# Contexts' keys and values, modulation and state-free output placed between the steps of a recurrent scan, with a new order of loads around it

### What is the reference?

```python
def _L1_xattn_ref(builder_state, base_state, input_ids, program_probs, A, Bmat, Cmat, W_in, b_in, W_qkv, b_qkv, W_o, b_o, W_prog, b_prog, g1, beta1, g2, beta2):
    ...
    x = _layernorm(builder_state, g1, beta1)
    base_n = _layernorm(base_state, g1, beta1)
    x = residual + _mha(x, base_n, W_qkv, b_qkv, W_o, b_o)
    residual = x
    xn = _layernorm(x, g2, beta2)
    U = (xn @ W_in.T + b_in) @ Bmat

    def step(s, u_t):
        s = jax.nn.silu(s @ A.T) + u_t
        return (s, s)
    _, states = jax.lax.scan(step, jnp.zeros((builder_state.shape[0], S), U.dtype), U.transpose(1, 0, 2))
    ssm_out = jnp.einsum('tbs,sh->bth', states, Cmat)
    x = residual + ssm_out
    mod = program_probs.mean(axis=1) @ W_prog.T + b_prog
    return x + mod[:, None, :]

def _L2_xattn_ref(encoded, decoded, ...):
    def _attn(q_in, kv_in, resid, wq, bq, wk, bk, wv, bv, g, be, scale_by_seq, apply_triu):
        q = _heads(q_in @ wq + bq)
        k = _heads(kv_in @ wk + bk)
        v = _heads(kv_in @ wv + bv)
        qk = jnp.einsum('bhqd,bhkd->bhqk', q, k)
        ...
        a = jax.nn.softmax(qk, axis=-1)
        ...
        z = jnp.einsum('bhqk,bhkd->bhqd', a, v)
        ...
    x = _attn(decoded, decoded, decoded, sa_wq, ..., apply_triu=True)
    x = _attn(x, encoded, x, ca_wq, ..., apply_triu=False)
    y = jax.nn.relu(x @ ffn_w1 + ffn_b1) @ ffn_w2 + ffn_b2
    return _ln(y + x, ffn_g, ffn_b)

x = _L0_xattn_ref(x, ctx_1024, ...)                # self-attention with ALiBi, cross-attention, gated feed-forward
x = _L1_xattn_ref(x, ctx_1024, ..., ctxb_2048x64, ...)
x = _L2_xattn_ref(ctx_1024, x, ...)
x = _L3_xattn_ref(x, ctx_1024, mask_BxS2_bf1, ...)  # cross-attention with RMS norms and a mask
```

### Which lines change?

The projections of keys and values of units 8 to 11, with the normalised context of 10 and 11, the modulation row, the mask flag, and the part of the scan's output that needs no state (modulation and the inputs' own term through Cmat) are cut into 53 pieces. One piece takes the place of the filler matmul at every fourth step of the scan; the other steps keep their filler. VectorE takes these results out of PSUM. Behind the scan, the state's term goes through Cmat straight into the transposed layout and is added to what the pieces left there; the token-major output (ssm) follows later. Keys of units 6 and 7 get their own buffers, are sent part by part, and unit 6's are issued by ScalarE's queue. A Silu and an Exp on one column stand ahead of the scan and behind it, and ten fillers stand ahead of its first step. At the start, the input loads move behind the first query and key loads, the context's statistics move behind group 1's drain, and the second bfloat16 part of SA0's queries and of SA0's and SA2's keys is made by a maximum of the value with itself, not by a copy.

```diff
-WARM_UP = (8, 3, 2, 1)
+WARM_UP = (14, 3, 2, 1)
+FIRST_BURST = 10
+IN_SCAN = [("maskprep",), ("mod1",), ("mod2",), ("flag",), ("pre", 0), ("preT", 0), ("pre", 1), ("preT", 1)] + \
+          [x for u in (8, 9) for x in (("kproj", u), ("ksplit", u), ("kload", u), ("vproj", u))] + \
+          [("cnorm", 10), ("cT", 10), ("kproj", 10), ("ksplit", 10), ("kload", 10), ("vproj", 10),
+           ("cnorm", 11), ("cT", 11), ("kproj", 11), ("ksplit", 11), ("vproj", 11)]
+PIECES = {"mod1": 2, "mod2": 2, "flag": 1, "pre": 2, "preT": 2, "kproj": 4, "vproj": 4, "cT": 4}
+PIECE_AT = {6 + 4 * n: x for n, x in enumerate((item, i) for item in IN_SCAN for i in range(PIECES.get(item[0], 0)))}
+assert max(PIECE_AT) < T - 8
...
-    line([("inputs",)], ("kload", 1))
-    line([("qproj", 1)], ("ksplit", 0))
-    line([("oproj", 0)], ("inputs",))
-    line([("ctxstats",)], ("inputs",))
-    line([("glu", 2, 0)], ("inputs",))
+    line([("inputs", 0)], ("qload", 0))
+    line([("inputs", 1)], ("kload", 0))
+    line([("qproj", 1)], ("shift", 0))
+    line([("kproj", 1)], ("shift", 0))
+    line([("ctxstats",)], ("drain", 1))
+    line([("qload", 1)], ("inputs", 0))
+    line([("oproj", 0)], ("inputs", 0), ("inputs", 1))
+    line([("kproj", 2)], ("inputs", 0))
+    line([("ctxstats",)], ("inputs", 1))
+    line([("glu", 2, 0)], ("inputs", 1))
...
-    order = [0, 1, 2, 3, 4, 5, 8, 9, 6, 7, 10, 11]
-    source = {6: [("xT", 0)], 7: [("xT", 1)], 4: [("cT", 4)], 5: [("cT", 5)], 10: [("cT", 10)], 11: [("cT", 11)]}
+    order = [0, 1, 2, 3, 4, 5, 6, 7]
+    source = {6: [("xT", 0)], 7: [("xT", 1)], 4: [("cT", 4)], 5: [("cT", 5)]}
     for i, u in enumerate(order):
         line([("kproj", u), *([] if UNITS[u][0] in (SA0, SA2) else [("krest", u)]), ("ksplit", u), ("kload", u)], *source.get(u, []), *([("ksplit", order[i - 1])] if i else []))
         line([("vproj", u)], *source.get(u, []))
     line([("kload", 5)], last_values(0))
-    for b in range(B):
-        line([("kload", 2 * CA2 + b)], last_values(2 * CA0 + b))
-        line([("vproj", 2 * SA2 + b)], ("mod1",))
-        line([("vproj", 2 * CA2 + b)], last_values(2 * CA0 + b))
-        line([("vproj", 2 * CA3 + b)], ("flag",))
-    line([("kload", 10)], ("maskprep",))
-    line([("kload", 11)], ("maskprep",), last_values(7))
-    contexts = [4, 5, 10, 11]
+    line([("kload", 11)], ("scan",), last_values(7))
+    contexts = [4, 5]
...
-    line([("scan",)], ("uproj", 4), ("uproj", 5), ("finish", last_group(5)), ("mod2",), ("vproj", 9), ("kload", 9))
+    line([("scan",)], ("uproj", 4), ("uproj", 5), ("finish", last_group(5)), ("vproj", 5), ("kload", 5), last_values(1))
     for b in range(B):
-        line([("ssm", b), ("xT", b), ("qproj", 2 * SA2 + b), ("qsplit", 2 * SA2 + b), ("qload", 2 * SA2 + b)], ("scan",))
-    line([("cnorm", 10)], ("scan",))
+        line([("xT", b), ("qproj", 2 * SA2 + b), ("qsplit", 2 * SA2 + b), ("qload", 2 * SA2 + b)], ("scan",))
+        line([("ssm", b)], ("xT", b), ("shift", GROUP_AT[(6, 0)]))
+        line([("zadd", 2 * SA2 + b)], ("ssm", b))
+    line([("kproj", 6)], ("xT", 1))
+    line([("vproj", 6)], ("scores", GROUP_AT[(6, 0)], 3))
+    for kind in ("qproj", "kproj", "vproj"):
+        line([(kind, 7)], ("shift", GROUP_AT[(6, 0)]))
...
+        kp_self = [w_sb[:, at:at + PARTS * T // 2].bitcast(BF16).rearrange("p (n t) -> p n t", n=PARTS) for at in (W_COLS["q1"][0], W_COLS["w3"][0])]
+        spare = sb("spare", [128, 1])
...
+                if item == ("inputs", 0):
+                    sp.dma_start(ctxT_sb[:, :, :], ctx_t).then_inc(in_ctx, 16)
+                    sp.dma_start(w_sb[:, W_FIRST:W_NEXT], w[:, W_FIRST:W_NEXT]).then_inc(in_next, 16)
+                    for b in range(B):
+                        sp.dma_start(X[b][:, :, :], x_tok[b]).then_inc(in_next, 16)
...
+                elif item == ("kload", 7):
+                    sp.wait_ge(late_cleared, 2)
+                    for part in range(PARTS):
+                        if part < 2:
+                            sp.wait_ge(k_parts[1], 2 + part + 1)
+                        else:
+                            sp.wait_ge(keys_split, KSPLITS.index(7) + 1)
+                        for n in range(TERMS):
+                            if K_TERM[n] == part:
+                                sp.dma_start(k_term(7, n).rearrange("p (h t) -> p h t", t=T), key_parts(7)[:, part, :]).then_inc(k_landed[7], 16)
...
+            def piece(key, i):
+                kind, last = key[0], None
+                dst = claim(pe, key) if i == 0 else ring[BANK[key][0]]
+                if kind == "mod1":
+                    for kt in range(4):
+                        last = nc.tensor.matmul(dst[0:P_PROG, i:i + 1], probs_sb[:, i, kt, :], inv_col[:, :], start=(kt == 0), stop=(kt == 3))
+                elif kind == "mod2":
+                    if i == 0:
+                        taken(pe, ("mod1",))
+                    to = dst[0:1, i * 128:(i + 1) * 128]
+                    nc.tensor.matmul(to, ones_row[:, 0:1], row_sb[:, ROW["bprog"], :], start=True, stop=False)
+                    last = nc.tensor.matmul(to, pmean[:, i:i + 1], W("prog", P_PROG), start=False, stop=True)
+                elif kind == "flag":
+                    pe.wait_ge(mask_done, 2)
+                    last = nc.tensor.matmul(dst[:, 0:B], ones_row[:, :], flag_row[:, :], start=True, stop=True)
+                elif kind == "pre":
+                    b = key[1]
+                    taken(pe, ("mod2",))
+                    to = dst[:, i * 128:(i + 1) * 128]
+                    nc.tensor.matmul(to, ones_row[:, :], modrow[:, b, :], start=True, stop=False)
+                    last = nc.tensor.matmul(to, UT[:, i * 128:(i + 1) * 128, b], W("cmat", S_STATE), start=False, stop=True)
+                elif kind == "preT":
+                    taken(pe, ("pre", key[1]))
+                    last = nc.tensor.transpose(dst[:, i * 128:(i + 1) * 128], X[key[1]][:, i, :], id_sb[:, :])
+                elif kind == "cT":
+                    pe.wait_ge(cn_done, CNORMS.index(key[1]) + 1)
+                    last = nc.tensor.transpose(dst[:, i * 128:(i + 1) * 128], cn[:, i, :], id_sb[:, :])
+                elif kind == "kproj":
+                    layer, src = UNITS[key[1]][0], key_source(pe, key[1])
+                    last = nc.tensor.matmul(dst[:, i * 128:(i + 1) * 128], W(f"k{layer}"), src[:, i * 128:(i + 1) * 128], start=True, stop=True)
+                elif kind == "vproj":
+                    layer, src = UNITS[key[1]][0], key_source(pe, key[1])
+                    to = dst[:, i * 128:(i + 1) * 128]
+                    if layer != CA3:
+                        nc.tensor.matmul(to, ones_row[:, :], row_sb[:, ROW[f"bv{layer}"], :], start=True, stop=False)
+                    last = nc.tensor.matmul(to, src[:, i * 128:(i + 1) * 128], W(f"v{layer}"), start=(layer == CA3), stop=True)
+                if i == PIECES[kind] - 1:
+                    last.then_inc(full(key), 1)
...
+                keep_clock(FIRST_BURST)
                 for t in range(2, T):
                     pe.wait_ge(scan_g, t - 1)
                     nc.tensor.matmul(scan_ps[:, (t - 1) * B:t * B], W("at", S_STATE), G[:, t - 1, :], start=False,
                                      stop=(t == T - 1), skip_group_check=True).then_inc(scan_h, 1)
-                    keep_clock(1)
+                    if t in PIECE_AT:
+                        piece(*PIECE_AT[t])
+                    else:
+                        keep_clock(1)
...
-                    turn(item, X[item[1]])
+                    b = item[1]
+                    if b == 0:
+                        pe.wait_ge(first_state, 1)
+                        pe.wait_ge(scan_g, T - 1)
+                    dst = claim(pe, item)
+                    nc.tensor.matmul(dst[:, 0:T], W("cmat", S_STATE), G[:, :, b], start=True, stop=True).then_inc(full(item), 1)
...
-                    pe.wait_ge(states_done, 1)
                     dst = claim(pe, item)
                     for qt in range(QT):
-                        to = dst[:, qt * 128:(qt + 1) * 128]
-                        nc.tensor.matmul(to, ones_row[:, :], modrow[:, b, :], start=True, stop=False)
-                        last = nc.tensor.matmul(to, G[:, qt * 128:(qt + 1) * 128, b], W("cmat", S_STATE), start=False, stop=True)
+                        last = nc.tensor.matmul(dst[:, qt * 128:(qt + 1) * 128], G[:, qt * 128:(qt + 1) * 128, b], W("cmat", S_STATE), start=True, stop=True)
...
+                elif item == ("warm", 0):
+                    nc.scalar.activation(spare[:, :], col_sb[:, 0:1], ACT.Silu)
...
+                    nc.scalar.activation(spare[:, :], col_sb[:, 0:1], ACT.Exp)
...
+                    if UNITS[u][0] == SA0:
+                        nc.vector.tensor_tensor(qp[b][:, 1, :], qr[b][:, :], qr[b][:, :], ALU.max).then_inc(q_parts[b], 1)
+                    else:
```

(84 more changed lines are left out.)

83 lines of the change are left out of this document (43 added, 40 removed).

### What did one profiled run look like?

How to read it: one execution, slowest core, us unless ns; L and a number is a source line. 1 busy time by engine, 2 the same in 40 slices (tenths; PEclk the granted TensorE clock), 3 DMA queues, 4 the chain that set the end, 5 groups by cost and what they waited for, 6 DMA issues and landing times.

```text
span 645.2 us, 10190 instructions
## 1 busy us (share of the span) xinstructions
PE 547.7 (85%) x3808; PEld 279.7 (43%) x3808; DVE 314.0 (49%) x810; ACT 261.5 (41%) x578; POOL 123.9 (19%) x123
## 2 busy tenths in 40 slices
PE   3879988899979776999999999859967899488795
PEld 2536533345636423455555555525523334133332
DVE  7643567987357562000000000566466884587772
ACT  2034453656344533333333332235613557146463
POOL 9343031001220113930000000024731001010000
PEclk8679997999687979999999998659966999779898
DMA  6702041000021010000000000230131010200000
GB/s 178 259 29 53 2 105 31 18 2 3 9 71 45 25 50 2 0 1 1 1 1 1 1 0 1 75 78 3 18 76 15 26 10 9 42 2 14 14 11 9
DMA packets 41563, 20.80 MB, mean 32 GB/s; under 512 B 19481, under 2 KB 40602, under 8 KB 41371
## 3 DMA queue, kind: packets, MB, share of 16 engines
q1 hardware_dynamic: 37820, 15.05, 9.7%
q10 hardware_dynamic: 3692, 5.09, 2.3%
HBM read 6.54 MB, written 0.79 MB: 11 GB/s over the span
## 4 chain that ended last, share of the span: by engine, by line
PE 55%; DVE 18%; DMA 8%; issue 6%; SPq 6%; ACT 5%; ACTq 1%; POOL 1%; DVEq 0%; POOLq 0%
PE st_ps L878 13%; DVE rowmax L1218 10%; PE st_ps L890 8%; PE st_ps L833 7%; PE o_ps L870 6%; PE ring L806 4%; DMA q_pack<-shift_t 4%; PE ring L783 3%; PE ring L949 2%; SPq L714 2%; SPq L741 2%; ACT probs_e L1053 2%; PE ring L960 2%; DMA tri_sb<-in_tri 1%; PE ring L909 1%
## 5 line engine op out<-in xcount | busy, mean ns | idle before, releaser
L1218 DVE TENSOR_REDUCE rowmax<-ring 128x1 f32<-128x512 f32 (+1 forms) x288 | 184.2, 684 | 37.4 <-PE ring L806 32.6
L1053 ACT ACTIVATE probs_e<-st_ps 128x1024 f32<-128x1024 f32 x144 | 145.0, 1024 | 111.6 <-PE st_ps L833 89.7
L878 PE MATMUL st_ps<-dist_sb,idb_sb 128*128 128x512 bf16 x268 | 103.5, 392 | 0.0
L806 PE MATMUL ring<-k_odd,q_pack 96*128 96x256 bf16 (+1 forms) x224 | 71.6, 381 | 16.3 <-DMA q_pack<-qp 7.2
L1164 ACT ACTIVATE w_sb<-st_ps 64x2 f32<-64x2 f32 x255 | 42.1, 165 | 92.3 <-PE st_ps L890 92.2
L890 PEld LDWEIGHTS st_ps<-w_sb 64*64 64x64 f32 x508 | 47.7, 131 | 59.3 <-ACT w_sb L1164 59.3
L890 PE MATMUL st_ps<-w_sb 64*64 64x2 f32 x508 | 69.4, 204 | 0.4 <-ACT w_sb L1164 0.4
L1434 POOL TENSOR_TENSOR rs<-ve,half 128x2 f32<-128x2 f32 x20 | 14.4, 721 | 278.4 <-DVE ve L1289 210.3
L1395 DVE TENSOR_TENSOR w_sb<-w_sb 64x512 f32<-64x512 f32 x1 | 0.7, 684 | 135.6 <-ACT w_sb L1164 135.6
L833 PE MATMUL st_ps<-q_pack,k_odd 128*128 128x256 bf16 x320 | 55.5, 285 | 8.4 <-DMA q_pack<-shift_t 5.3
L806 PE MATMUL ring<-k_even,q_pack 96*128 96x512 bf16 x128 | 50.3, 424 | 7.3 <-DMA q_pack<-qp 3.4
(11 more groups left out here) (182 smaller groups left out, 633.3 us busy)
## 6 DMA issues: line engine op xcount, KB each, us to landing
q_pack<-qp SPq DMA_DIRECT2D x72, 64.0 KB, 2.0
k_even<-kp SPq DMA_DIRECT2D x24, 128.0 KB
k_odd<-kp SPq DMA_DIRECT2D x24, 128.0 KB, 2.5
w_sb<-in_w ACTq DMA_DIRECT2D x1, 2048.0 KB
tok_sb<-in_toks ACTq DMA_DIRECT2D x1, 832.0 KB, 4.8
k_odd<-kp ACTq DMA_DIRECT2D x12, 64.0 KB
k_odd<-kp SPq DMA_DIRECT2D x12, 64.0 KB
q_pack<-shift_t SPq DMA_DIRECT2D x44, 4.0 KB
```

The source lines that it names most:

```text
L806: last = nc.tensor.matmul(to, q_rows(u, 0, rows_n)[:, h * T + qt * 128:h * T + (qt + 1) * 128], k_rows(u, 0, rows_n)[:, h * n_keys:(h + 1) ...
L878: nc.tensor.matmul(st_ps[1][:, 0:512], idb_sb[:, :], dist_sb[:, :, :].rearrange("p t k -> p (t k)"), start=True, stop=True)
L1053: nc.scalar.activation(probs_e[n % 3][:, :], st_ps[n % 2][:, :], ACT.Exp, scale=exp_scale(STEPS[n][0])).then_inc(exp_done, 1)
L1218: nc.vector.tensor_reduce(rowmax[gi % 2][:, qt, j0:j0 + n], src[:, :].rearrange("p (h k) -> p h k", h=n), AX_X, ALU.max)\
```

### How fast was the old version?

| What | Value |
| --- | --- |
| Profiled execution, its own time | 647.07 us |
| Span in the trace | 645.2 us |
| Mean granted TensorE clock, share of full speed | 0.893 |
| Busy over the span: PE, DVE, ACT, POOL | 547.7, 314.0, 261.5, 123.9 us |
| First and last Silu of the scan start at | 261.37 and 395.57 us |
| 0 to 40 us: PE, DVE busy; DMA share | 22.31, 27.15 us; 0.56 |
| 40 to 120 us: PE, DVE busy | 72.19, 45.97 us |
| 120 to 180 us: PE, DVE busy | 56.56, 38.26 us |
| 280 to 370 us (in the scan): PE, DVE busy | 90.00, 0.00 us |
| 400 to 420 us: PE, DVE busy; granted clock | 16.68, 10.69 us; 0.59 |
| 420 to 500 us: PE, DVE busy; granted clock | 61.51, 48.06 us; 0.77 |

### Faster or slower?

Change in run time: +11.6%.

The changed kernel takes 723.12 us (720.72 to 723.72, four runs) against 648.06 us, a ratio of 1.1164 with a 95% interval of 1.1122 to 1.1206: 11.6% slower. In 10 of its 27 executions in this study the kernel before itself took 725 to 730 us, with a mean granted clock of 0.75 to 0.76 in the nine where it is on record, and the comparisons leave those out.

What follows compares the result with a forecast made beforehand. The scan was taken as bound by one step's latency, not the filler. Gains of 12 (start), 5 (units 8, 9), 12 (behind the scan) and 3 (units 10, 11), less 4 for fillers and overrunning pieces, gave 620 us, range 607 to 633.

Steps and rivals of the forecast that it cites:

- The failed step is the first: Scan: bound by one step's latency, period 0.53 us; the 0.39 us filler lies in TensorE's Silu wait, other work almost free.
- the sum: Whole kernel: 12 + 5 + 12 + 3 - 4 = 28 us less, 648 to 620 us.
- The rival named for a slower outcome: Scan: pieces wait for undrained banks, each of 53 costs over a 0.53 us period, start gives nothing; about 655 us; slower 0.04.
- The start: Ahead of the scan: 12 us less from statistics and cast, 5 us less from units 8 and 9.
- 12 us for the statistics and the cast: Start: context statistics no longer ahead of row maxima, 3.29 us cast gone from ahead of first scores; 12 us less.
- 5 for units 8 and 9 leaving the stages ahead: Stage with TensorE nine tenths busy: their keys and values leave, about 3 us per unit, 5 us counted in all.
- 15 us were forecast: Behind the scan: 12 us less from earlier first transposed scores, 3 us less from units 10 and 11 leaving.
- first transposed scores after 16 us: Behind the scan: they come 16 us after the last Silu instead of 28.5, counted as 12 us less.

### Why was the prediction wrong?

It forecast 620 us, 28 less than before; the kernel takes 723, 75 more. The failed step is the first: that the scan is bound by a step's latency, that the filler lies in TensorE's wait, and that the scan can therefore take other work "for almost nothing". At a granted clock of 1.00 that is nearly right for some pieces and less so for others: in a run whose pieces began only at step 36, a step with a key piece took 0.62 us and the one with the first value piece 1.03, against 0.53 without. But the filler was there for the clock, and the sum had no term for the clock.

**The main cause is TensorE's granted clock in the scan.** With pieces in the filler's place it fell to 0.50 of full speed, 1.2 of 2.4 GHz, 3.0 us behind the first piece, and stayed there for the remaining 220 us of the scan. A step without a piece then took 0.84 us in place of 0.53, since small matmul and filler both ran longer and the filler came onto the chain. The scan took 227.6 us in place of 134.4: 93.2 us, against a loss of 76 in the whole span. About 62 of these are the 201 steps without a piece (201 x 0.31); the rest are the 53 steps with one, also at the low clock, and 2 us of burst. The clock alone accounts for most of it: when the kernel before, with no piece in it and two fillers left out, ran its scan at 0.50, the scan took 212.2 us, 78 more than at 1.00.

**That it comes with the replacement is shown from both sides.** With the pieces moved behind the loop, a filler at every step again and all else as changed, the clock was 1.00 through the scan and the kernel took 674.2 us, although the pieces then cost about 40 us by themselves. With the pieces left in and two fillers at each step, the clock was 1.00 as well, and the kernel took 702.1 us. In all 16 executions of the changed kernel and of three variants with every piece left among single fillers, the mean granted clock was 0.75 to 0.79, and the time 705 us or more.

**But the single filler is marginal without any piece.** The unedited kernel took 725 to 730 us in 10 of 27 executions, and wherever the clock of these is on record, its mean was 0.75 to 0.76. In the run with two fillers left out the clock fell 1.6 us ahead of the first missing one. So the pieces turned into a rule what the kernel before met now and then. The run with two pieces put into the kernel before, 252 of its 254 steps untouched, took 732.5 us with the fall 1.7 us behind the first of them; it cannot show that this piece set off the fall.

**It is not one odd kind of piece.** The first two pieces, of one-column matmuls, were the natural suspects. With keys and values first and all pieces beginning at step 36, the clock outlived more than thirty steps of plain filler and four key pieces, and fell 2.0 us behind the first value piece; the kernel took 706.3 us. Nor is a filler behind each piece enough: that took 746.8 us, at the low clock. What it is in a piece that makes the clock fall was not separated and stays open.

**The low clock lasts because one filler a step does not bring it back.** In the changed kernel, three fillers a step between steps 60 and 83 brought it to 1.00 within 3 us, and it fell again 3.2 us behind the stretch. The Trainium skill, "TensorE: Matmul & The Clock Gate", section "What's actually happening", says that the throttled clock is the default state and that activity releases it. The trace agrees in direction. It does not agree if the profile's busy time is taken for that activity: TensorE was recorded busy for 211.97 of 219 us, at a clock of 0.50 throughout.

**The rival named for a slower outcome was the wrong one.** It was that pieces wait for banks that VectorE has not freed, at over a period each, about 655 us. The trace shows no such wait: TensorE's waits in the changed kernel's scan add up to 7.3 us, each of them for the Silu. And with the clock held up by a double filler the whole scan, pieces included, took 211.3 us, less than with the single filler. No rival spoke of the clock, although the kernel before names its filler keep_clock and its profile has a row for the granted clock.

**The start was right in kind; that the size fits is partly luck.** Forecast were 12 us for the statistics and the cast, and 5 for units 8 and 9 leaving the stages ahead; the scan began 17.2 us earlier. But in the traces of five variants with the same code ahead of the scan it began anywhere from 240.7 to 253.9 us, and in two of the kernel before, with little changed in the scan, at 258.8 and 262.3, so single traces give the gain to some 10 us only. The cast of 3.29 us became a maximum of 0.42. How the 17.2 us divide between the two was not tried.

**Behind the scan, 15 us were forecast and none came**: 249.7 against 249.5 us. The first row maxima did come sooner, 13.6 us behind the last Silu against 20.3. But the step "first transposed scores after 16 us" failed, with 29.3 measured against 28.5 before: TensorE's list now has about 10 us of values, projections and token-major output ahead of them, run at the low clock, and the order is fixed. That is read from the chain; it was not tried with another order. With the clock at 1.00 through the scan (double filler) the stretch behind took as long, 249.9 us, and there too the clock fell to 0.50, 7 us behind the scan. So the low clock in the scan is not what took this gain.

### What carries over to other kernels?

An instruction whose result nobody reads may hold up the engine's clock; ahead of putting other work in its place, ask what the clock will be in that stretch and price the stretch at both levels, because the fall reaches every step behind it. Read the granted clock beside the busy share, which was over 95% of the scan at 1.00 and at 0.50 alike. When such a loop is slow, thicken the filler for a stretch first and read the granted clock there: one trace tells whether the clock can be brought back. And do not take one profile at 1.00 as proof that the clock is safe: the profile of the kernel before did not show how little its filler had in hand.

### What did the runs show of the hardware that was not expected?

- One fall is enough for the whole loop. In the kernel before with two fillers left out, the clock fell to 0.50 at 263.8 us and was still 0.50 at 470 us, with TensorE recorded busy for 205.49 of the last 206 us.
- The filler of the kernel before has little in hand: that fall came ahead of the first missing filler, at a place where the code is that of the kernel before.
- More work was faster: two fillers in place of one took the changed kernel from 723.1 to 702.1 us, and its scan from 227.6 to 211.3 us.
- In the kernel before, a cast of 128x256 on VectorE took 3.28 us while GpSimd cleared a buffer for 3.51 us, and 0.29 us at other places. In the changed kernel, a maximum of a value with itself, over the same shape and types, took 0.42 us, also in the middle of such a clearing.
